# Attention on one core: values and denominators of two slots taken together in every second slot

## What was changed

In an odd slot n, from 3 on, TensorE takes the values and denominators of slots n - 3 and n - 2 one after the other; in an even slot it takes none. Scores and jobs stay in their slots, with two jobs ahead of the place of the values. The two calls behind the loop, for slots 178 and 179, are as before.

```diff
                 todo_now = plan[n % SLOTS] if i + 1 < PAIRS else []
                 for j in todo_now[0:2]:
                     job(i + 1, j)
-                if n >= 2:
+                if n % 2 == 1 and n >= 3:
+                    values(n - 3)
                     values(n - 2)
                 for j in todo_now[2:]:
                     job(i + 1, j)
```

## The computation

```python
qkv = (x @ Wqkv).reshape(B, T, 3, H, HD)
q, k, v = (qkv[:, :, 0], qkv[:, :, 1], qkv[:, :, 2])
scores = jnp.einsum('bqhd,bkhd->bhqk', q, k) * jnp.float32(HD) ** (-0.5)
attn = jax.nn.softmax(scores, axis=-1)
out = jnp.einsum('bhqk,bkhd->bqhd', attn, v).reshape(B, T, D)
return out @ Wproj
```

## The kernel as it stood

| what | value |
|---|---|
| time, median of three runs (lowest, highest) | 2306.51 us (2302.76, 2307.52) |
| the profiled execution's own time | 2309.6 us |
| its span | 2307.5 us |
| granted TensorE clock, mean | 0.889 of full speed |
| busy TensorE, VectorE, ScalarE, GpSimd | 1833.3, 1406.9, 978.7, 579.3 us |
| attention slots: first and last matmul of the values and denominators | 1291.2 and 1872.6 us |

### Its profile

How to read it: one execution, slowest core, us unless ns; L and a number is a source line. 1 busy time by engine, 2 the same in 40 slices (tenths; PEclk the granted TensorE clock), 3 DMA queues, 4 the chain that set the end, 5 groups by cost and what they waited for, 6 DMA issues and landing times. The chain is left out here.

```text
span 2307.5 us, 31809 instructions
## 1 busy us (share of the span) xinstructions
PE 1833.3 (79%) x11858; PEld 1000.9 (43%) x11859; DVE 1406.9 (61%) x2665; ACT 978.7 (42%) x1648; POOL 579.3 (25%) x479
## 2 busy tenths in 40 slices
PE   5757996299999699969467989898989977328992
PEld 2324443145555356535334445454545434215661
DVE  8996645787767331267456586777777643636423
ACT  0003214287777320155040565666666850425430
POOL 6970000053333100014010232323333420530003
PEclk9998996589999899869767899999999989559996
DMA  6002100001101342021100000000000011268536
GB/s 257 1 28 73 46 1 0 21 9 34 34 30 34 117 137 69 1 74 42 39 21 1 28 15 8 14 8 15 8 1 1 1 42 35 62 224 277 180 110 227
DMA packets 75095, 134.27 MB, mean 58 GB/s; under 512 B 10582, under 2 KB 42838, under 8 KB 74944
## 3 DMA queue, kind: packets, MB, share of 16 engines
q1 hardware_dynamic: 68960, 105.84, 13.5%
q0 software_dynamic: 5984, 26.39, 3.4%
HBM read 85.37 MB, written 46.83 MB: 57 GB/s over the span
## 5 line engine op out<-in xcount | busy, mean ns | idle before, releaser
L1540 POOL TENSOR_TENSOR a_p_lo<-a_work,a_p_hi 128x832 f16<-128x832 f32 (+3 forms) x110 | 196.4, 1789 | 476.1 <-ACT a_p_hi L1664 476.1
L982 POOL TENSOR_TENSOR x<-g_work,g_p_hi 128x832 f16<-128x832 f32 (+1 forms) x60 | 112.2, 1871 | 478.6 <-ACT g_p_hi L977 478.6
L1710 DVE TENSOR_REDUCE a_maxima<-bank 128x1 f32<-128x418 f32 x360 | 198.0, 587 | 31.9 <-PE bank L1795 27.4
L1655 ACT ACTIVATE a_work<-bank 128x416 f32<-128x416 f32 (+2 forms) x360 | 165.8, 513 | 54.5 <-PE bank L1817 53.5
L1664 ACT ACTIVATE a_p_hi<-a_work 128x832 f16<-128x832 f32 (+2 forms) x180 | 161.6, 898 | 5.2
L74 PE MATMUL bank<-g_p_hi,h_hi 128*128 128x416 f16 (+1 forms) x480 | 163.6, 341 | 0.0
L76 PE MATMUL bank<-g_p_hi,h_lo 128*128 128x416 f16 (+1 forms) x480 | 163.1, 340 | 0.0
L75 PE MATMUL bank<-x,h_hi 128*128 128x416 f16 (+1 forms) x480 | 163.0, 340 | 0.0
L1795 PE MATMUL bank<-a_k,a_q 128*128 128x418 f16 x360 | 121.2, 366 | 46.6 <-DVE a_maxima L1710 33.0
L381 POOL TENSOR_SCALAR e_one_src<-e_iota,e_table 125x128 f16<-125x128 f16 x192 | 136.7, 730 | 18.4 <-DVE e_table L445 18.4
L570 PE MATMUL bank<-e_one_key,e_one_src 125*128 125x240 f16 x640 | 102.5, 271 | 37.6 <-DVE e_one_src L469 29.2
(11 more groups left out here) (334 smaller groups left out, 4792.6 us busy)
## 6 DMA issues: line engine op xcount, KB each, us to landing
x_w<-in_L_ffn_W SPq DMA_DIRECT2D x48, 384.0 KB, 4.1
slot_rows<-e_zeros SPq DMA_DIRECT2D x1, 10368.0 KB, 38.1
x_row<-slot_rows SPq DMA_DIRECT2D x27, 384.0 KB, 3.7
slot_out<-x_y SPq DMA_DIRECT2D x27, 384.0 KB, 2.5
x<-in_x SPq DMA_DIRECT2D x2, 3456.0 KB
qkv_w<-in_L_ffn_Wqkv SPq DMA_DIRECT2D x18, 384.0 KB, 3.4
w<-in_L_gnn_W SPq DMA_DIRECT2D x4, 1536.0 KB, 6.7
w<-in_L_gnn_W SPq DMA_DIRECT2D x16, 384.0 KB, 5.8
```

The costliest lines, as they stand in the source:

```text
L982: pool.tensor_tensor(self.lo[:, u % 2, k:k + 2, 0:w], work, self.hi[:, u % 2, k:k + 2, 0:w], ALU.subtract).then_inc(self.lo_ready, 1)
L1540: eng.tensor_tensor(p_lo[0:r, n % RING, :, 0:w], work[0:r, n % RING, :, 0:w], p_hi[0:r, n % RING, :, 0:w], ALU.subtract).then_inc(lo_ready ...
L1655: ins = act.activation(work[0:r, n % RING, hd, 0:w], s.ps[2 * (n % 2) + hd][0:r, 0:w], ACT.Exp, scale=scale)
L1710: ins = dve.tensor_reduce(maxima[0:rows(t), hd * NT + t, g:g + 1], bank[0:rows(t), 0:BLOCKS[g][1]], AX.X, ALU.max)
```

## On the chip

Run time went up by 1.4%.

The kernel with the change takes 2338.97 us (median of four runs, 2335.58 to 2343.82) against 2306.49 us before: a ratio of 1.0143, 95% interval 1.0123 to 1.0164. It is 32.5 us slower. The profiled execution took 2341.18 us with a span of 2339.1 us, at a mean granted clock of 0.89, as before (0.889).

A forecast was written before the change was run, and what follows sets the result against it. TensorE was taken to set the pace in the first five head pairs, where it stops mostly waiting for VectorE's maxima. Terms: +20 - 5 - 4 = +11 us, giving 2318 us, range 2297 to 2332.

The forecast's parts named there:

- The direction: Whole kernel: slower, from 2306.49 to 2318 us; chances slower 0.63, same 0.13, faster 0.24.
- that term: Even slots with maxima, first five pairs: third maximum waits for the first's bank; 50 x 0.4 = 20 us more.
- the quiet price: Even slots: third maximum could go at 0.35 us, bank free after 0.98; new wait 0.63, 0.4 net of the saved visit.
- took 4 us off: Slots with maxima: some of the new wait replaces waits already there (28.3 us of TensorE idle), so 4 us less.
- the prediction's own terms for the slots with maxima: First five pairs: 20 us more from third maxima of even slots, less 4 us for waits already there.
- The saved visits: Five pairs: 75 fewer visits to the 64-column tiles, about 0.2 us each; 50 in slots with maxima, 25 elsewhere.
- 5 us come off for certain: Slots without maxima, first five pairs: 25 saved visits x 0.2 = 5 us less.
- The last pair: Last head pair: ScalarE about as full as TensorE (45.3 and 48.5 of 50 us), so no change expected.
- The prediction's strongest way to the other side: Maxima slots: VectorE's spare time covers the new wait, all 75 visits pay, 15 us off, 2291 us; faster had 0.24.

## Afterwards

### Why the prediction was right in its direction and wrong in its size

**The main cause.** A slot is the attention of one block of queries with one tile of keys. In 20 of the 30 slots of a pair of heads TensorE also makes three products for the next pair, of which VectorE takes the row maxima. In these slots with maxima TensorE was busy for 89% of the time before and VectorE for 79%, and two banks couple them. The values of one slot, 1 us of matmuls, were the stretch in which VectorE emptied a bank. Put together for two slots they are longer (1.9 us) than what VectorE has to read from two banks (1.2 us), so it runs dry; and the next slot, with no values, offers it three maxima at once, of which the third waits for the bank of the first. That wait stands in all 50 even slots and sums to 59.4 us. TensorE's idle time for maxima rose from 28.3 to 67.1 us in all, VectorE's for something to read from 26.9 to 56.8. With the values put together only in slots without maxima the kernel took 2306.5 us, as before, so the loss comes from the slots with maxima. It is not the later release of ScalarE's ring: with a ring of five in place of four the kernel took 2336.3 us.

**The direction was right**, with its reason: the prediction said that the third maximum of an even slot waits for the bank of the first, and gave this 0.63 us, 0.4 net of a saved visit to the 64-column tiles. In a quiet pair of slots the third maximum starts 1.03 us after the first two began, where 0.35 was possible, and the pair of slots takes 5.14 us where it took 4.68.

**The step that failed is the size of that term.** The prediction took the quiet price for all 50 even slots (50 x 0.63 = 31.5 us) and then took 4 us off, since some waits were there already. Measured, the waits in even slots sum to 59.4 us, 1.19 each, and 20.6 us of the earlier 28.3 went; the net is 38.8 us more, not 27.5. VectorE's bursts make the new wait longer: its other work (low parts, weight splits) falls on even slots, where no values now stand over it. Slots 10 and 11 took 10.8 us together in three of the five head pairs where they took 7.1: a weight split of 2.16 us, a stand of TensorE of 2.23 us, and then half clock, which alone lengthens slot 11 from 5.2 to 6.9 us, 5 us in all.

The prediction put the clock at nothing. Before, half clock cost an estimated 5.9 us in slots 24 and 25 (four pairs beside the one that was spared); with the change it cost 5 us in slot 11 and an estimated 7.7 in slots 24 and 25 (beside the same slots with the splits moved). That is about 7 us more.

With the splits moved behind the maxima the changed kernel took 2314.0 us and the kernel before 2296.6: so 17.4 of the 32.5 us are left without them, and 15 come from them. The 17.4 lie near the prediction's own terms for the slots with maxima (20 - 4 = 16), in part by luck: the waits in even slots were larger there too (39.7 for 31.5 us), and more of the earlier ones went with them (9.7 for 4).

**The saved visits** were priced at about 0.2 us each, from the distances between the starts of matmuls. The issue waits in front of the values fell from 44.0 to 15.0 us, and from the values of one slot to the next there are 0.18 us, as between any two matmuls inside. A step into or out of them costs about 0.1 us more than that. The Trainium skill (TensorEngine Tiling (Array Packing), Key Properties) says that a change of tiling mode drains TensorE; the steps in this trace agree, at about 0.27 us in place of 0.175. But "5 us come off for certain" in the slots without maxima was wrong: 1.1 came off. With the pairing there alone nothing did, since in slot 26 the values had also stood over a wait (for the stack of maxima, 0.3 us before, 6.2 then).

**The sum.** From the first scores to the last the attention takes 33.2 us longer. Waits for maxima give 38.8, the clock 7, the other slots and the last pair -1.6; so 11 us must have come off in the slots with maxima, where 50 saved visits were to give 10. The list of waits counts a stand only from the modelled end of the matmul before it, so this sum is rough.

**The last pair** was forecast to stay, and did (50.8 and 50.3 us): ScalarE is busy 47.9 of 50 us there. The prediction's strongest way to the other side, that VectorE's spare time would cover the new wait, did not happen: the wait stands in every even slot.

**What stays open.** With late splits in both kernels TensorE's waits for maxima differ by 30.0 us (47.4 and 17.4), and those in front of the third maximum of even slots are the only ones that grew, from 1.6 to 39.7. How much of their length comes from VectorE's dry time in the longer stretch of values was not separated; the two follow on one another. Nor was an order found that gives the time back. With the 60 maxima dealt two to even and four to odd slots the kernel took 2309.6 us, nearly as before, but with the late weight splits as well 2326.7 us, since then the odd slots' maxima meet VectorE's reciprocal and a product held up by GpSimd (2.11 for 0.59 us), and the splits cost time in their new place.

### What to carry to other kernels

Before work is put together to save switches, ask what each single piece stood over: here 1 us of matmuls was the time in which another engine emptied one of two banks. Compare the length of the joined piece with what the buffers hold for the other engine (1.9 against 1.2 us), and price the new wait in the slots where that engine's other work falls, not in the quiet ones. Leave room for the clock: with the same waits for maxima, the slots with maxima took 373.0 us with eight falls to half clock, and 360.2 us without any (the execution with the ring of five).

### What the runs showed of the hardware

A VectorE operation with both inputs in SBUF that starts while a GpSimd operation with two such inputs runs ends only after it: the weight split took 0.95 us alone and 2.16 us when GpSimd's low part, begun 0.42 us earlier, still had 1.34 us to go (1437.85 to 1439.19), which leaves 0.82 for its own work; a product took 0.59 us alone and 2.11 us behind GpSimd. An operation with one input in a bank was not held up: it took its 0.42 us while GpSimd ran.

```profile
1535.78 1.78 POOL L1540 TENSOR_TENSOR a_p_lo<-a_work,a_p_hi 128x836 f16<-128x836 f32 x1 [13.80 <-ACT a_p_hi L1664]
1536.83 0.42 DVE L1696 SCALAR_TENSOR_TENSOR a_k<-bank,a_k 64x256 f16<-64x256 f32 x1 [0.99 <-ACT a_k L1628]
```

The reductions from the banks took 0.584 to 0.586 us (medians) in all runs. The Trainium skill (SBUF — State Buffer, SBUF: two separate sides) describes this as an exclusive lock of a port pair that VectorE with two SBUF inputs and GpSimd share, held by whoever starts first; the numbers here agree with it. In a profile the blocked time stands as busy time of VectorE.

TensorE's granted clock fell from 2.4 to 1.2 GHz eight times in the first five pairs of the changed kernel's profile, and four times in the kernel before; the distance between the starts of two 416-column matmuls then was 0.35 us in place of 0.175. How long TensorE had stood did not tell whether the clock would fall. After 2.23 us in slot 10 it fell in three pairs of four, after 2.23 us in slot 14 in none of four, and after stands of 1.54 and 1.06 us in slots 23 and 24 in all five. In the kernel before it fell after four of five stands of 2.42 us, and where the product was held up, during three of five stands of 3.09 us. With the ring of five the waits for maxima were the same, and the clock did not fall once in the slots with maxima. None of this was to be seen in the quiet rows.
